# Two chained attention layers on one core: padded products, a shorter opening, a halved last image and another order

### What is the reference?

```python
# layer 0, per image, xf is [256, 128]
f, g, hv = xf @ wf + bf, xf @ wg + bg, xf @ wh + bh      # 16, 16 and 64 columns
o = softmax(g @ f.T) @ hv @ wo + bo
y = concat([gamma * o + xf, xf]) @ wc + bc
y = relu((y - bn_mean) * bn_scale / sqrt(bn_var + 1e-3) + bn_bias)
# layer 1, 8 heads of 16 channels
xp = avg_pool_3x3_stride2(y)                               # 64 pixels
q, k, v = y @ w_q + b_q, xp @ w_k + b_k, xp @ w_v + b_v
out = concat_heads(softmax(q @ k.T / 4) @ v) @ w_o + b_o + y
```

### What does the change do?

- **Padding.** `weights_1`, the two products of `weights_c` (formerly in `weights_2`) and `project_v` use all 128 rows and columns. For this wo_t is moved beside the identity in `prep`, and xp_sum gets 64 zero columns (one memset on GpSimd).
- **The opening.** `WARM` is 512 and 128 columns, the fill of 256 between `weights_1` and `scores_0(0)` is gone, and image 0's f and g are copied out by ScalarE (`keep_f`, `keep_g`) in place of VectorE.
- **Halves.** Image 3's last part (`turn_o`, `rsum_1`, `norm_1`, `turn_o` on TensorE, `keep_oc`, `conv_1`, `result`, store) is done in two halves of 128 pixels; image 1's result goes by ScalarE and GpSimd, its `norm_1` by VectorE.
- **Order.** All engines' steps are in another order, banks are dealt anew, and some steps change engine: `pool_rows` of images 0 and 3 on GpSimd takes two thirds of `pool_windows` off VectorE, `norm_0(3)` and `pool_mean(0)` go from GpSimd to VectorE.

```diff
-WARM = (512, 512, 256)
+WARM = (512, 128)
-FG_BY = ("dve", "dve", "act", "dve")
+FG_BY = ("act", "dve", "dve", "dve")
-POOL_ON = ("dve", "dve", "dve", "dve")
+POOL_ON = ("pool", "dve", "dve", "pool")
...
             def weights_1():
-                mm(bk[0:DH, WOW_BANK, wow_at], p_("wo_t"), p_("wc1"), start=True, stop=True).then_inc(wow_ps, 1)
+                mm(bk[:, WOW_BANK, wow_at], prep[:, wo_wide], p_("wc1"), start=True, stop=True).then_inc(wow_ps, 1)
...
             def weights_2():
-                mm(bk[:, W3_BANK, w3_at], p_("wh_t", slice(0, DH)), wow[0:DH, :], start=True, stop=True)
-                mm(bk[:, W3_BANK, c_at], p_("wc1"), p_("bo"), start=True, stop=False)
-                mm(bk[:, W3_BANK, c_at], wow[0:DH, :], p_("bh", slice(0, DH)), start=False, stop=True).then_inc(w3_ps, 1)
+                mm(bk[:, W3_BANK, w3_at], p_("wh_t"), wow[:], start=True, stop=True).then_inc(w3_ps, 1)
+
+            def weights_c():
+                mm(bk[:, C_BANK, c_at], p_("wc1"), p_("bo"), start=True, stop=False)
+                mm(bk[:, C_BANK, c_at], wow[:], p_("bh"), start=False, stop=True).then_inc(c_ps, 1)
...
-                    mm(bk[0:POOLED, V_BANK[b], 0:C], xp_sum[:, b, :], l_("wkv")[:, C:2 * C], start=True, stop=True).then_inc(v_ps, 1)
+                    mm(bk[:, V_BANK[b], 0:C], xp_sum[:, b, :], l_("wkv")[:, C:2 * C], start=True, stop=True).then_inc(v_ps, 1)
...
             weights_1()
-            fill(256)
-            pe.wait_ge(fg_dve, 1)
+            pe.wait_ge(g_act, 1)
             scores_0(0)
...
+            act.wait_ge(fg_ps, 1)
+            keep_f(0)
+            keep_g(0)
             act.wait_ge(max0_ready, 1)
             exp_0(0, 0)
...
+            pe.wait_ge(o_half_normed[0], 1)
+            turn_o_half(3, 0)
+            turn_o_half(3, 1)
+            pe.wait_ge(oc_kept["act"], 3)
             conv_1(2)
-            pe.wait_ge(oc_kept["act"], 3)
-            conv_1(3)
+            pe.wait_ge(res_copied, 2)
+            pe.wait_ge(oc_half_kept[0]["dve"], 1)
+            conv_1_half(3, 0)
+            pe.wait_ge(oc_half_kept[1]["act"], 1)
+            conv_1_half(3, 1)
```

More of the change, by code:

```diff
@@ L97, in build @@
         ident = p_("ident")
+        wo_wide = slice(at_p["wo_t"].start, at_p["wo_t"].start + P)
         x_rest = sb("x_rest", B - 1, N)
@@ L284, in _ @@
             norm_0(1, 1)
[L285 to L292, removed]
+            pool.wait_ge(y_kept, 1)
+            pool_rows(0)
             pool.wait_ge(q_copied, 1)
             bias_q(0)
+            pool.wait_ge(xp_summed, 2)
+            pool_mean(1)
+            pool.wait_ge(q_copied, 2)
+            bias_q(1)
             pool.wait_ge(xp_summed, 3)
             pool_mean(2)
+            pool.wait_ge(y_kept, 4)
+            pool_rows(3)
             pool.wait_ge(xp_summed, 4)
             pool_mean(3)
-            pool.wait_ge(q_copied, 2)
-            bias_q(2)
             pool.wait_ge(q_copied, 3)
@@ L423, in attend_1 @@
             def attend_1(b, s):
+                bank = O2_BANK[b] if b in HALVED and s == 1 else O_BANK[b]
                 for j in range(J):
@@ L460, in _ @@
             weights_2()
+            weights_c()
             pe.wait_ge(x1_in, 16)
@@ L530, in _ @@
-            pe.wait_ge(v0_kept["act"], 2)
-            conv_x(3)
-            pe.wait_ge(xp_summed, 3)
-            project_v(2)
[L534 to L538, removed]
+            pe.wait_ge(late_in, 16)
+            pe.wait_ge(y_kept, 1)
+            queries(0)
+            pe.wait_ge(p0_normed[1]["dve"], 1)
+            pe.wait_ge(pt0_kept[1]["act"], 2)
+            turn_0(2, 1)
@@ new lines, in _ @@
+            conv_p(1)
+            pe.wait_ge(pt0_kept[1]["dve"], 1)
+            values_0(3)
+            turn_0(2, 0)
+            pe.wait_ge(q_copied, 1)
+            conv_x(2)
+            pe.wait_ge(xp_made["dve"], 1)
+            pe.wait_ge(y_kept, 2)
+            project_k(0)
+            pe.wait_ge(p0_normed[0]["dve"], 2)
+            turn_0(3, 0)
+            pe.wait_ge(p0_normed[1]["dve"], 2)
+            turn_0(3, 1)
+            pe.wait_ge(v0_kept["act"], 1)
+            project_v(0)
@@ new lines, in _ @@
+            pe.wait_ge(pt0_kept[0]["act"], 2)
+            conv_p(2)
+            queries(1)
+            pe.wait_ge(q_biased, 1)
+            pe.wait_ge(pt0_kept[0]["act"], 3)
+            pe.wait_ge(keys_made, 1)
+            scores_1(0)
+            pe.wait_ge(y_kept, 3)
+            conv_x(3)
+            pe.wait_ge(xp_made["pool"], 1)
+            pe.wait_ge(q_copied, 2)
+            project_k(1)
+            conv_p(3)
+            pe.wait_ge(max1_ready, 1)
+            pe.wait_ge(xp_made["pool"], 2)
@@ L663, in _ @@
             keep_pt0(0, 1)
-            keep_v0(1)
-            act.wait_ge(pt0_ps[0], 1)
-            keep_pt0(0, 0)
             act.wait_ge(max0_ready, 3)
@@ L669, in _ @@
             exp_0(2, 1)
+            act.wait_ge(y_ps, 1)
+            norm_relu(0)
             act.wait_ge(pt0_ps[0], 2)
             keep_pt0(1, 0)
-            act.wait_ge(y_ps, 1)
-            norm_relu(0)
+            act.wait_ge(pt0_ps[1], 2)
+            keep_pt0(1, 1)
+            act.wait_ge(q_ps, 1)
+            keep_q(0)
+            act.wait_ge(max0_ready, 4)
+            exp_0(3, 0)
+            exp_0(3, 1)
+            act.wait_ge(y_ps, 2)
+            norm_relu(1)
+            act.wait_ge(v0_ps, 4)
+            keep_v0(3)
             act.wait_ge(pt0_ps[0], 3)
             keep_pt0(2, 0)
-            act.wait_ge(max0_ready, 4)
-            exp_0(3, 0)
-            act.wait_ge(y_ps, 2)
-            norm_relu(1)
-            exp_0(3, 1)
-            act.wait_ge(q_ps, 1)
-            keep_q(0)
-            act.wait_ge(pt0_ps[0], 4)
+            act.wait_ge(pt0_ps[1], 4)
+            keep_pt0(3, 1)
             keep_pt0(3, 0)
@@ L719, in _ @@
             copy_res(0)
-            act.wait_ge(oc_ps, 4)
-            keep_oc(3)
-            act.wait_ge(res_made["dve"], 3)
-            store(3)
+            act.wait_ge(oc_ps, 3)
+            keep_oc(2)
+            act.wait_ge(res_ps, 2)
+            copy_res(1)
+            act.wait_ge(oc_half_ps[1], 1)
+            keep_oc_half(3, 1)
+            act.wait_ge(res_made["dve"], 1)
+            store(2)
+            act.wait_ge(res_half_made[1], 1)
+            store_half(3, 1)
         @block.vector
@@ L742, in keep_c @@
             def keep_c():
[L743 removed]
+                v.tensor_scalar(bn_const[:], bk[:, C_BANK, c_at], p_("gamma"), p_("bc"), ALU.mult, ALU.add).then_inc(c_kept, 1)
             def max_0(b):
@@ L844, in _ @@
             rsum_0(1, 0)
-            dve.wait_ge(v0_ps, 3)
-            keep_v0(2)
+            dve.wait_ge(pt0_ps[0], 1)
+            keep_pt0(0, 0)
+            dve.wait_ge(v0_ps, 2)
+            keep_v0(1)
             dve.wait_ge(exp0_done[1], 2)
@@ L850, in _ @@
             max_0(2)
-            dve.wait_ge(pt0_ps[1], 2)
-            keep_pt0(1, 1)
+            dve.wait_ge(v0_ps, 3)
+            keep_v0(2)
             dve.wait_ge(exp0_done[0], 3)
             rsum_0(2, 0)
-            dve.wait_ge(rsum0_ready[0], 3)
-            norm_0(2, 0)
             dve.wait_ge(exp0_done[1], 3)
@@ L923, in _ @@
             rsum_1(2)
-            dve.wait_ge(o_ps, 4)
-            turn_o(3)
-            dve.wait_ge(o_turned, 4)
-            rsum_1(3)
-            dve.wait_ge(rsum1_ready, 4)
-            norm_1(3)
-            dve.wait_ge(oc_ps, 3)
-            keep_oc(2)
-            dve.wait_ge(res_ps, 2)
-            result(1)
+            dve.wait_ge(o_half_ps[1], 1)
+            turn_o_half(3, 1)
+            dve.wait_ge(o_half_ps[0], 1)
+            turn_o_half(3, 0)
+            dve.wait_ge(o_half_turned[1], 1)
+            rsum_1_half(3, 1)
+            dve.wait_ge(o_half_turned[0], 1)
+            rsum_1_half(3, 0)
+            dve.wait_ge(rsum1_half_ready[1], 1)
+            norm_1_half(3, 1)
+            dve.wait_ge(rsum1_half_ready[0], 1)
+            norm_1_half(3, 0)
+            dve.wait_ge(oc_half_ps[0], 1)
+            keep_oc_half(3, 0)
             dve.wait_ge(res_ps, 3)
             result(2)
-            dve.wait_ge(res_ps, 4)
-            result(3)
+            dve.wait_ge(res_half_ps[0], 1)
+            result_half(3, 0)
+            dve.wait_ge(res_half_ps[1], 1)
+            result_half(3, 1)
 def windows(start, high):
```

289 lines of the change are left out of this document (154 added, 135 removed).

### What did one profiled run look like?

One profiled execution on the slowest core, in us unless ns is written; L12 is line 12 of the kernel. 1 busy time (PEld: TensorE's weight loads), 2 busy tenths in 40 slices (PEclk: granted clock), 3 DMA queues, 4 the chain that ended last, 5 costly groups with the idle time before them and its releaser, 6 DMA issues.

```text
span 43.7 us, 1525 instructions
## 1 busy us (share of the span) xinstructions
PE 38.4 (88%) x655; PEld 27.8 (64%) x655; DVE 26.4 (61%) x63; ACT 18.4 (42%) x50; POOL 14.1 (32%) x33
## 2 busy tenths in 40 slices
PE   3999999999999999999999998997798969699300
PEld 3433547988877585979848786785676945478000
DVE  0000054489747799698799779869299204986700
ACT  3900000771949979303800543832703496543000
POOL 5945000029890006991050055031000730416000
PEclk9999999999999999999999999999999999999999
DMA  0299862000000000012403350223031000000391
GB/s 0 43 342 317 233 269 96 0 0 15 0 0 0 0 0 0 0 30 42 63 0 83 98 120 15 58 69 60 0 97 39 0 0 0 15 0 0 130 305 45
DMA packets 4054, 2.82 MB, mean 65 GB/s; under 512 B 2384, under 2 KB 3664, under 8 KB 4048
## 3 DMA queue, kind: packets, MB, share of 16 engines
q1 hardware_dynamic: 3904, 2.60, 20.8%
q10 hardware_dynamic: 144, 0.13, 0.9%
HBM read 1.94 MB, written 0.79 MB: 62 GB/s over the span
## 4 chain that ended last, share of the span: by engine, by line
PE 79%; ACT 7%; DVE 6%; issue 2%
PE bk L448 11%; PE bk L356 8%; PE bk L427 6%; PE bk L347 5%; PE bk L364 5%; ACT pt L640 5%; PE bk L395 5%; PE bk L336 5%; PE bk L351 4%; PE bk L342 4%; PE bk L379 3%; PE bk L412 3%; DVE res L818 3%; PE bk L419 3%; DVE nmax L797 3%; PE bk L320 3%
## 5 line engine op out<-in xcount | busy, mean ns | idle before, releaser
L623 ACT ACTIVATE p<-bk,nmax 128x256 f32<-128x256 f32 x8 | 3.7, 469 | 6.7 <-DVE nmax L746 6.7
L797 DVE TENSOR_REDUCE nmax<-bk 128x16 f32<-128x1024 f32 x4 | 4.9, 1225 | 1.6 <-PE bk L395 1.6
L640 ACT ACTIVATE pt<-bk 128x512 f32<-128x512 f32 x8 | 4.4, 602 | 3.3 <-PE bk L419 3.3
L448 PE MATMUL bk<-const-float32-0.0 128*128 128x512 f32 (+1 forms) x8 | 5.0, 776 | 0.8 <-PEq L1002 0.8
L251 POOL TENSOR_TENSOR xp<-xp_sum,late 128x128 f32<-128x128 f32 x4 | 2.6, 640 | 8.8 <-DVE xp_sum L767 8.8
L231 POOL TENSOR_TENSOR p0n<-p,rsum 128x256 f32<-128x256 f32 x6 | 3.6, 614 | 5.6 <-DVE rsum L750 5.6
L730 DVE TENSOR_TENSOR fg<-bk,first 128x256 f32<-128x256 f32 x3 | 1.3, 421 | 5.9 <-PE bk L322 5.9
L356 PE MATMUL bk<-pt,val 128*128 128x256 f32 x16 | 4.2, 386 | 0.0
L804 DVE STREAM_TRANSPOSE o_px<-bk 128x512 f32<-128x512 f32 x4 | 2.7, 690 | 2.5 <-PE bk L427 2.5
L448 PEld LDWEIGHTS bk<-const-float32-0.0 128*128 128x128 f32 x8 | 2.1, 293 | 3.0 <-issue 3.0
L257 POOL TENSOR_TENSOR o_rows<-o_px,rsum 128x256 f32<-128x256 f32 x3 | 1.8, 621 | 6.8 <-DVE rsum L807 6.8
(11 more groups left out here) (87 smaller groups left out, 73.6 us busy)
## 6 DMA issues: line engine op xcount, KB each, us to landing
late<-in_late SPq DMA_DIRECT2D x1, 548.0 KB, 5.3
vals<-v_d SPq DMA_DIRECT2D x8, 64.0 KB, 2.2
out_t<-res SPq DMA_DIRECT2D x3, 128.0 KB, 1.9
prep<-in_prep SPq DMA_DIRECT2D x1, 291.5 KB, 2.8
x_rest<-in_x_rest SPq DMA_DIRECT2D x1, 256.0 KB, 3.5
v_d<-v_rows SPq DMA_DIRECT2D x4, 64.0 KB, 2.4
first<-in_first SPq DMA_DIRECT2D x1, 161.5 KB, 2.3
x_rest<-in_x_rest SPq DMA_DIRECT2D x1, 128.0 KB, 3.2
```

The costliest lines, as they stand in the source:

```text
L448: mm(bk[:, FILL_BANK, 0:cols], zeros[:, 0:P], zeros[:, 0:cols], start=True, stop=True)
L623: sc.activation(p0[:, b, t, :].rearrange("n (m k) -> n m k", m=2), bk[:, k:k + 2, 0:P], ACT.Exp, bias=nmax0[:, b, t:t + 1], scale=1.0, acc ...
L640: sc.activation(pt1[:, b, s], group(ST_BANK[b])[:, :, s * P:(s + 1) * P], ACT.Exp, scale=1.0 / TEMP).then_inc(exp1_done[s], 1)
L797: v.tensor_reduce(nmax1[:, b, :, 0:S2 * E], group(S1_BANK[b])[:, :, 0:S2 * P].rearrange("n j (k m) -> n j k m", m=M), AX.X, ALU.max, negat ...
```

### How long did it take before?

| | us |
|---|---|
| runs of the kernel before | 45.35, 45.62 (median), 46.13 |
| the profiled execution | 45.82 |
| its span in the trace | 43.70 |
| outside the span | 2.12 |

### Faster or slower?

Faster: a run takes 5.3% less time than it did.

| | before | after |
|---|---|---|
| runs, us | 45.35, 45.58, 45.62, 46.13 | 42.98, 43.07, 43.19, 45.22 |
| median | 45.60 | 43.13 |
| profiled execution, its span | 45.82, 43.7 | 42.98, 41.1 |

The ratio is 0.9465, with a 95% interval of 0.9405 to 0.9524: 5.4% faster, where 4% (43.8 us) was predicted, inside the range and clear of the 2%. The ratio leaves out the slow run of each side, 46.13 and 45.22, and neither of them left a trace.

The account below looks back on a forecast made before the run. It took TensorE as the bound until 25.75, then TensorE alternating with VectorE and ScalarE; -1.6 + 0.0 - 0.35 - 0.1 (late) + 0.2 = -1.85 us gave 43.8 us, range 43.0 to 46.0.

Parts of the forecast that it names:

- The opening: Up to the first `max_0`: shorter zeros let it start at 5.57 instead of 7.18, -1.6 us.
- The late-clock rivals: TensorE's clock rises one step late, 45.1 us, or stays low through the first softmax, 46.9 us; chance 0.14 each.
- The softmax: Layer 0, first to last `max_0`: loop unchanged at 2.7 us a step, 0.0 us.
- The middle: Last `max_0` to `max_1(1)`: VectorE waits less, 10.1 us where it took 10.47, -0.35 us.
- The section on the bound: Profile reading: TensorE 88% busy, the chain on it until `max_1(1)` at 25.75, then alternating with VectorE and ScalarE.
- The longer weight load: Four padded `project_v`: a rule that load time follows columns would make them 0.5 us longer; the chain contradicts it.
- The end: Image 2's `turn_o` to the last store's issue: halving costs 0.6 on VectorE, 2.0 follows instead of 2.36, +0.2 us.
- The sum: Whole kernel: all pieces total -1.85 us, from 45.82 to 43.97 profiled, 43.77 as a median.
- VectorE and the hand-offs: Rival: lateness on nearly gapless VectorE makes the middle +0.6 and the end +0.5, 45.0 us; chance 0.12.
- Padding without effect: Rival: full products stay at 0.36 us in `project_v`'s place, 44.2 us; chance 0.06.

Follow-up runs that it names:

- a_pooldve: Changed kernel with the 3x3 sums of images 0 and 3 wholly on VectorE, no pool_rows on GpSimd; 43.41, 45.68, 46.88 and 46.88 us, no ratio.
- a_nofill: Changed kernel without the zeros ahead of the first load (`WARM` empty); 45.11 to 46.03 us, ratio 0.998.
- b_open: Kernel before with fills of 512 and 128 columns and no fill between weights_1 and scores_0(0); 47.94, 47.77, 44.64, 44.69 us, ratio 0.979.
- a_narrow: Changed kernel with weights_1, weights_2, weights_c and project_v at 64 rows or columns again; 43.86, 43.93, 47.27, 47.42 us, ratio 0.962.
- b_pad: Kernel before with project_v alone padded to 128 columns, memset included; ten runs from 44.49 to 45.89 us, ratio 0.978.

### Why was the prediction right, and where its steps were not?

*The opening* was right to 0.02 us: image 0's products, `weights_1` at the lower level and the scores at the higher one began at 3.16, 4.17 and 4.99, where the sum had 3.1, 4.15 and 5.07. (The 1.70 ns a column of the zeros mixes in some at the higher level, as the last ones before show; two traces with all zeros at the lower level give 1.77 to 1.80, and 640 columns still end ahead of the load.) It is right for this execution, and in part by luck: the sum took the clock's rise from one trace, and the traces here have it anywhere from 4 to 13 us, two with the same opening at 5.0 and 10.4. The late-clock rivals named what can happen, and their price came out: 2.35 us by their rule for a rise at 10.4, where `a_pooldve` took 2.3 more than its fastest run; 3.1 for one near 12, where the profiled execution of `a_nofill` took 3.05 more than that of the kernel after; and `b_open`, near 13, took 3.3 more than its fastest run. Two of the ten runs of the kernel after lie above 44.5, which does not speak against their chances of 0.14 each, but is too little to size them.

*The softmax*, 2.70 us a step before, 2.66 after: right. The 0.11 that it gained is the padding of the weights, which the prediction counted at nothing because it lies beside `max_0(0)` and the exponentials. It saves 0.28 (two products of one column take 0.12 and 0.22 for 0.31 and 0.31), and by `a_narrow` 0.14 of it arrive at the last `max_0`.

*The middle* failed in one step, though it stayed within its bounds: "this is not on VectorE's path and counts only where VectorE waits for TensorE". I had read VectorE's row of instructions as nearly gapless and counted the padding within the 0.35; `a_narrow` shows 0.47 in the middle and 0.34 more from there to `max_1(2)`, `b_pad` 0.78 and 0.13. The section on the bound had said it rightly: the chain stays on TensorE until 25.75, and in `b_pad` what shortens it is worth its full price. In the new order it is worth less up to `max_1(1)`, since there the chain of the last 4.4 us ahead of it is VectorE's, from 18.79 on, and more behind it: with narrow products the new order takes 3.70 us from `max_1(1)` to `max_1(2)`, the old one 3.50, and padded both take 3.4.

*The longer weight load* was rightly set aside: the load is longer (198 ns in the kernel after against 134), the chain shorter.

*The end*: halving was to cost 0.6 ahead and gain 0.4 behind. VectorE's pairs were cheaper than taken (two half transposes 0.71, two reciprocals 0.31, two products 0.46 in the trace, for 0.9, 0.4 and 0.68), so the last issue comes 0.16 sooner where it was to come 0.2 later, but from there to the span's end it takes 0.2 more than before. In sum the halves are worth nothing or cost 0.2.

*The sum* does not rest on errors that cancel. The profiled execution came out 0.99 below the 43.97 of the sum: 0.44 from the middle, 0.36 from the end, 0.11 from the softmax, 0.2 from the time outside the span, which the sum left as it was, and 0.2 back from the last store; the rest is small.

*VectorE and the hand-offs* did not come. *Padding without effect* is refuted twice.

### What carries over to other kernels?

Where the chain of waits runs unbroken on one engine, believe it over the count of another engine's work: what that engine saves there, the stations behind it show in full. Try the small edits by themselves: two of them, the opening and the padded `project_v`, gave here what the whole change gave. On TensorE, count the changes of product shape along the chain: a product of 64 columns between full ones cost 0.14 for itself and about as much for the one behind it, and zeros were cheaper than the change of shape. Judge an opening by the spread of many runs and not by one trace, since the moment at which the clock rises moves it by some 3 us.

### What did the runs show of the hardware that was not expected?

The column for the granted clock reads 1.00 while products stream at half rate, in the opening of every trace and up to 13 us in `b_open`; only the durations show the level. The moment of the rise is not fixed by the program: two executions with the same opening, the same to 0.01 us, have it at 5.0 and at 10.4. With few zeros at the start or none it can come as late as 12 to 13 us although TensorE works nearly without a pause. The one traced execution without zeros rose at 12, and all four of its runs took 45.1 us or more; with 640 columns some runs are above 44.5, with 768 none of six was.
